# The scan's triangle applied to B times C instead of to the decay differences

## The diff under test

The two mask products per chunk go. In their place VectorE multiplies B.C (128x128, in PSUM) by a triangle of ones and zeros into a tile `bct` in SBUF, and `mix` multiplies min(exp(difference), 1) by it, with both operands in SBUF. The tile `mask` and its cast go, `bct` and the semaphore `triangled` are new, and the tiles `own_X`, `own_XN`, `own_XT` and `own_MV` are allocated after the layer instead of before it.

```diff
@@ fused_macaron_kernel: own = dict(...) is moved behind mamba(env)
@@ mamba_scan
-        mask = sb("mask", [P, 4, P], BF16)
+        bct = sb("bct", [P, 2, P])
...
+        triangled = sem("triangled")
@@ sums_copied (TensorE), decays (ScalarE)
-                pe.wait_ge(prep, 3)
+                pe.wait_ge(prep, 2)
...
@@ chunk_differences (TensorE)
                 for q in range(2):
                     pe.matmul(banks[q], cum, nsel[:, q * 512:(q + 1) * 512], start=True, stop=False)
-                    pe.matmul(banks[q], idb[:, :], mask[:, :, :].rearrange("p a b -> p (a b)"), start=False, stop=False)
                     for h in range(4):
                         k = 4 * q + h
                         mm = pe.matmul(banks[q][:, h * P:(h + 1) * P], sel[:, k * P:(k + 1) * P], cum, start=False, stop=(h == 3))
@@ rates (VectorE)
                 dve.tensor_copy(idb[:, :], w("ident"))
-                dve.tensor_copy(mask[:, :, :], w("negT").unsqueeze(1).to_broadcast([P, 4, P])).then_inc(prep, 1)
                 dve.memset(cs, 0.0).then_inc(cs_cleared, 1)
@@ mix (VectorE)
+            def triangle(ci):
+
+                p = ci % 2
+                dve.wait_ge(turned, ci + 1)
+                dve.wait_ge(xt_ready, ci + 1)
+                dve.tensor_tensor(bct[:, p, :], banks[2 + p][:, DI + 16:DI + 16 + P], w("tri"), ALU.mult).then_inc(triangled, 1)
+
             def mix(b, c):
                 ci = b * 4 + c
                 p = c % 2
+                triangle(ci)
                 dve.wait_ge(decay, ci + 2)
-                bcs = banks[2 + p][:, DI + 16:DI + 16 + P].unsqueeze(1).to_broadcast([P, MH, P])
-
-
-                dve.wait_ge(xt_ready, ci + 1)
-                dve.tensor_tensor(Eb[:, p, :, :], Eb[:, p, :, :], bcs, ALU.mult).then_inc(mixed, 1)
+
+
+                dve.wait_ge(triangled, ci + 1)
+                dve.scalar_tensor_tensor(Eb[:, p, :, :], Eb[:, p, :, :], 1.0, bct[:, p, :].unsqueeze(1).to_broadcast([P, MH, P]),
+                                         ALU.min, ALU.mult).then_inc(mixed, 1)
```

More of the change, by code:

```diff
@@ L105, in fused_macaron_kernel @@
         load_inputs(env, x_in, w_in, own_in)
+        tgate_rnn(env, "r0", weights=True)
+        mamba(env)
         own = dict(env, NT=TPG, X=sb("own_X", [P, TPG, D]), XN=sb("own_XN", [P, TPG, D]),
                    XT=sb("own_XT", [P, TPG * P]), MV=sb("own_MV", [P, TPG, 2]))
-        tgate_rnn(env, "r0", weights=True)
-        mamba(env)
         own.update(attention_tiles(own, ctx), WE=sb("WE", [P, E_COLS]), experts_landed=ctx.enter_context(nc.semaphore("experts_landed")))
@@ L1982, in decays @@
                 act.activation(ry, rt, ACT.Exp).then_inc(act_done, 1)
-                act.wait_ge(prep, 3)
+                act.wait_ge(prep, 2)
             def copy_sums():
```

## What the kernel has to compute

```python
dt = softplus(zxbcdt[..., -NHEADS:] + dt_bias)        # 8 heads
A = -exp(A_log)
xBC = silu(causal_conv1d(xBC))                        # -> x (8 heads x 32), B (16), C (16)

def step(h, inp):                                     # over time
    x_t, B_t, C_t, dt_t = inp
    dA = exp(dt_t * A)[:, :, None, None]
    h = dA * h + dt_t[:, :, None, None] * x_t[..., None] * B_t[:, None, None, :]
    y_t = einsum('bhpn,bn->bhp', h, C_t) + D_param[None, :, None] * x_t
    return (h, y_t)
```

## The kernel as it stood

| what | value |
| --- | --- |
| time, median of 3 runs | 821.46 us |
| profiled execution: its own time / its span (slowest core) | 818.15 us / 816.4 us |
| spans of the 8 cores | 812.6 to 816.4 us |
| TensorE busy in the span | 639.2 us (78%) |
| VectorE busy | 530.0 us (65%) |
| ScalarE busy | 355.3 us (44%) |
| GpSimd busy | 206.7 us (25%) |
| `mix` (L2206), 32 times | 38.7 us, 1211 ns each |
| exponential of the differences (L2025), 32 times | 33.0 us, 1030 ns each |
| mask products (L1902), 64 times | 379 ns each, from 127.2 to 312.8 us |

### One profiled run, no edit

The page is one execution under the profiler, slowest core; times in us unless marked ns, Lnnn a source line. Parts: engine busy times, 40 slices in busy tenths (PEclk is TensorE's granted clock), DMA queues, the critical chain, the costliest instruction groups (busy, mean ns, idle before and its releaser), DMA issues. The chain is left out here.

```text
span 816.4 us, 10811 instructions; the slowest of 8 cores (812.6 to 816.4 us)
## 1 busy us (share of the span) xinstructions
PE 639.2 (78%) x3615; PEld 382.6 (47%) x3649; DVE 530.0 (65%) x1447; ACT 355.3 (44%) x590; POOL 206.7 (25%) x289
## 2 busy tenths in 40 slices
PE   0899677999999996999799796898495524677975
PEld 0786354545544453677687362222253312443443
DVE  5466884778777777353497568882676767647623
ACT  1454346676666663332354332267231243132451
POOL 0300223434334442344662141000011302200000
PEclk9999777999999998899899796699697656578998
DMA  9100000000000000000300000200000000002000
GB/s 264 61 1 1 0 26 1 1 1 2 1 1 2 1 1 1 1 2 1 104 1 0 0 1 20 50 2 1 0 1 1 0 0 1 0 6 63 3 1 13
DMA packets 5727, 13.06 MB, mean 16 GB/s; under 512 B 1352, under 2 KB 4264, under 8 KB 5288
## 3 DMA queue, kind: packets, MB, share of 16 engines
q1 hardware_dynamic: 5240, 9.38, 4.0%
q10 hardware_dynamic: 432, 2.99, 1.1%
HBM read 9.25 MB, written 0.26 MB: 12 GB/s over the span
## 5 line engine op out<-in xcount | busy, mean ns | idle before, releaser
L1623 DVE TENSOR_REDUCE a_mx<-PS 128x1 f32<-128x512 f32 (+3 forms) x128 | 67.6, 583 | 21.0 <-PE PS L1453 12.6
L1563 ACT ACTIVATE a_Pb<-PS 128x1024 f32<-128x1024 f32 (+3 forms) x64 | 52.8, 866 | 58.4 <-PE PS L1488 29.6
L1873 PE MATMUL PS<-XT,W 128*128 128x512 f32 (+1 forms) x112 | 61.6, 662 | 0.0
L458 ACT ACTIVATE r_gates<-PS,W 128x256 f32<-128x256 f32 x96 | 41.0, 475 | 46.8 <-PE PS L415 44.7
L2206 DVE TENSOR_TENSOR XN<-XN,PS 128x1024 f32<-128x1024 f32 x32 | 38.7, 1211 | 20.6 <-ACT ms_xt L2018 18.0
L409 PE MATMUL PS<-XT,W 128*128 128x256 f32 x192 | 49.6, 396 | 1.6 <-DMA own_slot<-own 1.6
L415 PE MATMUL PS<-r_c,W 128*128 128x256 f32 x192 | 47.8, 386 | 0.0
L1451 PE MATMUL PS<-Ks,Qs 128*128 128x512 bf16 (+3 forms) x120 | 42.0, 394 | 6.5 <-DVE a_mx L1623 4.0
L2025 ACT ACTIVATE XN<-PS 128x1024 f32<-128x1024 f32 x32 | 33.0, 1030 | 24.8 <-PE PS L1905 24.7
L409 PEld LDWEIGHTS PS<-XT,W 128*128 128x128 f32 x192 | 37.9, 199 | 7.7 <-DMA own_slot<-own 2.0
L415 PEld LDWEIGHTS PS<-r_c,W 128*128 128x128 f32 x192 | 36.7, 196 | 4.8
(11 more groups left out here) (407 smaller groups left out, 1569.5 us busy)
## 6 DMA issues: line engine op xcount, KB each, us to landing
W<-w ACTq DMA_DIRECT2D x1, 1900.0 KB, 17.2
W<-w SPq DMA_DIRECT2D x1, 1900.0 KB, 21.1
WE<-e SPq DMA_DIRECT2D x1, 1536.0 KB, 7.5
X<-x SPq DMA_DIRECT2D x2, 512.0 KB, 9.0
X<-x ACTq DMA_DIRECT2D x2, 512.0 KB, 9.2
Qs<-a_qparts SPq DMA_DIRECT2D x12, 80.0 KB
Ks<-a_kparts SPq DMA_DIRECT2D x12, 80.0 KB
r_w_raw<-q SPq DMA_DIRECT2D x1, 560.0 KB, 7.9
```

The lines of the kernel that those rows point to most:

```text
L458: act.activation(gates[:, h_, k, :], banks[3 * h_ + k][:, 0:HALF], fn, bias=w(b)).then_inc(gate_ready, 1)
L1563: act.activation(Pb[:, kt % 2, 2 * pair:2 * pair + 2, q0:N], PS[:, 2 * pair:2 * pair + 2, q0:N], ACT.Exp).then_inc(exped, 1)
L1623: take(kind, n, lambda bank: dve.tensor_reduce(mx[:, g % 2, qt * JH + j:qt * JH + j + 1], bank[:, 0:cols], AX_X, ALU.max))
L1873: pe.matmul(banks[6 + (7 * v + k) % 2][0:rows, :], env["W"][:, a:a + rows], XT[:, bass.ds(b * N, N)], start=True, stop=True).then_inc(p1_f ...
```

## A guess before measuring

TensorE was taken to pace the scan, VectorE the middle of a batch. Seven batches gave 5 us, the cast 0.4, SBUF operands took 1 to 2 back: 4 us less, 817.5 us, 811.5 to 826 in 8 of 10 cases.

## Measured

Run time went down by 1.0%.

The changed kernel takes 812.68 us, the median of 4 runs (812.03 to 814.23), against 821.24 us for the kernel before beside it: a ratio of 0.9899 with a 95% interval of 0.9881 to 0.9917, so 8.6 us less.

A forecast was written before the change was run, and what follows sets the result against it.

The forecast's parts named there:

- That TensorE sets the pace of the scan, and a chunk gives back 0.44 us: Scan: TensorE, 96 to 99% busy, sets the pace; dropping two mask products frees 0.44 us per chunk, 14 us in all.
- In the middle of a batch VectorE becomes the pace, and 0.7 of 1.76 us reaches the next batch: Mid-batch in the scan: VectorE's added work limits the gain to about 0.7 of TensorE's 1.76 us per batch.
- the 0.5 us for the triangle's product and its wait: VectorE, each chunk: a 128x128 product from PSUM like the 335 ns row, plus 0.21 us wait for its result.
- Seven batches, 0.4 us for the cast and nothing for the tiles' place: Scan and before: seven batches save 5 us, the dropped mask cast 0.4 us; moving the tiles got no term.
- Both operands in SBUF take 1 to 2 us back: VectorE's large product in the scan: both operands in SBUF may slow it, costing 1 to 2 us of the gain.
- My way to the slower side: Large products beside GpSimd each take 0.5 us longer, time near 830 us; slower by over 0.2% given 0.27.

## Looking back

### Why the kernel became faster, and why the prediction fell short

**What happened.** Taking the two mask products per chunk from TensorE shortens a batch of the scan from 23.67 to 22.52 us, 1.15 us of the 1.76 us of issue time that four chunks free. This is the main cause of the gain. Over the seven and three quarter batches between the first and the last large product it is 8.9 us on the one core that kept its full clock, and 7.2 us on the median core, which lost some of it to stretches of half clock; the run is 8.6 us faster (821.24 to 812.68 us). With one of the two products of each chunk put back, a batch takes 22.96 us and the run 815.29 us; with both put back, all of VectorE's new work kept and its large product reading PSUM, 23.65 us and 821.77 us. So a batch at full clock gets shorter with each product that goes, which shows the products as the cause of its length.

Of the run's 8.6 us they do not explain all. With the scan of the changed kernel, but the mask's cast made again and the later layers' tiles in their old place, a batch took the same 22.52 us and the run 816.18 us, 3.5 us more than the changed kernel. So about two fifths of the gain are there only with the cast gone and the tiles moved. The profiles show up to 1.2 us of it ahead of the scan and 2 us as more half clock in the scan; which of the two edits does it, and why, stays open.

**That TensorE sets the pace of the scan, and a chunk gives back 0.44 us: right, but not on all of a batch.** (TensorE was busy for 165.3 to 167.8 of the 175 us from 135 to 310 us of the kernel before, 94 to 96%, where I had read 96 to 99%.) The table follows one batch, chunks 0 to 3, from ScalarE's copy of the inputs to the next (us after that copy's end; core 6 before, core 5 in the others):

| event | before | after | after, without the triangle's product |
| --- | --- | --- | --- |
| exponential of chunk 1 starts | 4.97 | 4.54 | 4.54 |
| products of chunk 1 end (TensorE) | 10.96 | 10.30 | 10.29 |
| exponential of chunk 3 starts | 14.72 | 14.06 | 14.04 |
| exponential of the next chunk 0 starts | 17.47 | 16.31 | 16.30 |
| first transposes of the next batch | 22.32 | 21.23 | 21.14 |
| the next copy ends | 23.67 | 22.52 | 22.49 |

Of the four pairs of mask products in a batch, the first shows in full (0.43 us) and the second by half (0.23 us). The third does not show: the exponential of chunk 3 starts when ScalarE's four activations for the convolution and its copy are done, not when TensorE is. The fourth shows again (0.5 us with it), and then ScalarE alone carries the time: exponential, table load and four activations, 4.8 to 4.9 us to the transposes in all three columns. In its rows before and after, the chain has only moved, from 248.41 and 252.60 us to 219.72 and 223.90 us:

```profile
248.41 1.02 ACT L2025 ACTIVATE XN<-PS 128x1024 f32<-128x1024 f32 x1 [1.70 <-PE PS L1905]
...
252.60 0.61 ACT L2051 ACTIVATE ms_xc<-ms_acc 128x512 f32<-128x512 f32 x1
```

```profile
219.72 1.02 ACT L2025 ACTIVATE XN<-PS 128x1024 f32<-128x1024 f32 x1 [1.20 <-PE PS L1905]
...
223.90 0.61 ACT L2051 ACTIVATE ms_xc<-ms_acc 128x512 f32<-128x512 f32 x1
```

With one activation, 0.65 us of ScalarE's work, left out there, and the triangle's product too, a batch took 21.87 us and the run 805.87 us; with the triangle's product alone left out they were 22.49 and 811.48 us. ScalarE's chain is thus shown to end last there.

**"In the middle of a batch VectorE becomes the pace, and 0.7 of 1.76 us reaches the next batch": this step failed.** The traffic on VectorE is as forecast: its wait of 0.73 us is gone and TensorE's wait for it at the last chunk has grown from 0.54 to 1.15 us. But that wait ends as ScalarE's chain runs, and the two come out together at the next batch's transposes, within 0.1 us. Without the triangle's product, and with B.C read from PSUM, TensorE's wait fell to 0.51 us, and the batch took 22.49 us, 0.03 us less. So the term was 1.15 us and not 0.7, which over 7.75 batches at full clock makes 8.9 us where the sum had 5, and I charged VectorE with what ScalarE holds back. A smaller miss was the 0.5 us for the triangle's product and its wait: from its start to the large product's start are 0.39 us, with 0.28 us of work where I had taken 0.34, and a wait for the own result of about 0.1 us where I had taken 0.21.

**Seven batches, 0.4 us for the cast and nothing for the tiles' place: too little.** The scan has 7.75 periods between its first and last large product. Making the cast again cost up to 1.2 us before the scan in the profiles; the medians of the two traces do not show it, as four cores after, and two before, were at half clock for 11.9 to 18.5 us of that stage. Cast and tiles together were worth 3.5 us of the run (816.18 against 812.68 us), where the sum had 0.4 us for the one and no term for the other; their shares stay open.

**"Both operands in SBUF take 1 to 2 us back": the mechanism is real, its price here nearly nothing.** The large product took 1.29 us on average after and 1.21 us before; the excess is mostly in one product of each batch, 1.45 us, and hides behind ScalarE. GpSimd pays more: its product of state and decay that met this one took 1.59 us, against 0.61 us before (core 5 after):

```profile
219.20 0.61 POOL L2078 TENSOR_TENSOR ms_xdt<-ms_xt,mb_dt 128x256 f32<-128x256 f32 x1
219.77 1.59 POOL L2084 TENSOR_TENSOR ms_Hd<-ms_H,mb_etot 16x256 f32<-16x256 f32 x1
```

The Trainium skill, page "SBUF — State Buffer", section "Who interferes with whom", says that a VectorE instruction with two inputs in SBUF and a GpSimd instruction that reads SBUF exclude each other, and that the order of issue decides which one waits. These traces agree that one waits for the other, by who comes first. In the changed kernel the large product (219.44 us) is ahead of that GpSimd product and GpSimd waits. With the mask products put back, the same product opened 0.09 us behind GpSimd's and took 2.65 us, so that it waited for the GpSimd instruction behind that one as well. That kernel needed 840.55 us; with the large product's second operand in PSUM and nothing else changed, 821.77 us.

My way to the slower side, 0.5 us more on every large product and about 830 us, did not come about in that form: even where the kernel was slower, one large product in four lost 1.42 us and the others next to nothing. The danger itself is real: beside the mask products the operand in SBUF costs 19 us, and in the changed kernel, where VectorE comes first, a batch loses at most 0.03 us.

**What the change lost.** The wait of 1.15 us has a price in clock: seven of 8 cores granted 1.2 GHz for one or two stretches of the scan, each 1.7 to 2.5 us of time, where before only two cores had any, 0.3 and 0.4 us. Without the triangle's product, and with B.C read from PSUM, one core in eight had such a stretch, and the median core, over four executions of each kernel, took 804.2 us instead of 806.5 us. The run gained only 1 us (811.48 us): the slowest core of its profiled execution had kept its clock in the scan, but took 41.7 us in the stage ahead of it, where the median is 38.5 us.

### What to carry to other kernels

Ask of each piece of work removed which wait it shortens: of four equal pairs of products here one showed nothing, as ScalarE's own queue ended last at that chunk. Then look for the engine whose chain has no gap on either side, not for the one that is busiest. Where VectorE and GpSimd run side by side, leave one operand of VectorE's large instructions in PSUM if it is there anyway. Where two kernels differ by a wait of TensorE, compare batches at full clock first, and count the half-clock stretches apart. And put the side edits of a change back by themselves: here a cast and the place of some tiles were worth 3.5 of 8.6 us.

### What the runs showed of the hardware

- With the mask products put back, VectorE's large product with both inputs in SBUF lost to two GpSimd instructions in a row, not to one: it opened 0.09 us after the first and, by its length, ran only when the second was done. It was 1.42 us late, and the second one's record ends 1.56 us after it opened. With one input in PSUM it ran beside the same two in 1.22 us. In the changed kernel it opened 0.24 us after a GpSimd instruction that had 0.37 us left, was 0.22 us late, and went ahead of the next one. What decides whether the next one gets in first was not tried.
- TensorE's granted clock in the scan goes with its wait before the last chunk's products. At 0.5 to 1.03 us of wait (five kernels), at most one core in eight had a stretch of several us at 1.2 GHz, and it was the end of the one at the scan's opening; at 1.15 us (two kernels) seven or all eight had one to four; at 2.4 us all eight had four to six, 17 to 31 us of a scan of 200 us. The stretches inside the scan began 0 to 1.6 us after the end of such a wait, yet not after each one. This is from one profiled execution of each kernel. Mean granted clocks over the whole execution, the core that kept its clock in the changed kernel's scan beside one that did not, and the worst core of the kernel with the mask products put back and both operands in SBUF:

```profile
core 5: 806.6 us, clock 0.875
core 6: 808.9 us, clock 0.867
```

```profile
core 6: 837.6 us, clock 0.857
```

- A wait of VectorE for its own 128x128 result cost about 0.1 us (0.39 us from start to start, at 0.28 us of work).
